# Copy order in step one, and small operations moved to GpSimd in step two, of a graph-attention kernel

**Profiler page.** How to read it: one execution, slowest core, us unless ns; L and a number is a source line. 1 busy time by engine, 2 the same in 40 slices (tenths; PEclk the granted TensorE clock), 3 DMA queues, 4 the chain that set the end, 5 groups by cost and what they waited for, 6 DMA issues and landing times.

```text
span 2346.7 us, 26070 instructions
## 1 busy us (share of the span) xinstructions
PE 2142.3 (91%) x8250; PEld 1378.1 (59%) x8250; DVE 2056.2 (88%) x3825; ACT 1938.7 (83%) x2849; POOL 729.3 (31%) x987
## 2 busy tenths in 40 slices
PE   7599999999999998998899999999999999999975
PEld 4377677777777676543356555555555555555554
DVE  5699999999999998238869999999999999999995
ACT  5899999999999996257379889889889889889844
POOL 2133443344334433002223232232232332332332
PEclk9699999999999999999999999999999999999987
DMA  7245544554455543332322121221121121122242
GB/s 255 76 111 133 111 98 108 124 111 110 99 123 111 121 94 77 102 98 43 53 53 55 51 45 49 51 57 37 51 58 36 51 58 42 48 56 51 46 117 68
DMA packets 85166, 190.03 MB, mean 81 GB/s; under 512 B 12193, under 2 KB 65056, under 8 KB 85024
## 3 DMA queue, kind: packets, MB, share of 16 engines
q0 software_dynamic: 26208, 61.37, 16.8%
q1 hardware_dynamic: 56496, 125.48, 16.1%
q10 hardware_dynamic: 2320, 1.48, 0.2%
HBM read 154.19 MB, written 34.10 MB: 80 GB/s over the span
## 4 chain that ended last, share of the span: by engine, by line
DVE 48%; PE 24%; ACT 16%; POOL 5%; issue 5%; DMA 0%; SPq 0%; DVEq 0%; ACTq 0%; POOLq 0%
DVE junk L1910 17%; PE bank L1143 11%; ACT junk L1451 6%; DVE logits L2077 6%; DVE small L1954 5%; DVE logits L1946 4%; PE bank L1117 4%; DVE small L1852 3%; POOL small L1736 3%; DVE small L1837 3%; PE bank L1133 2%; ACT logits L1344 2%; PE bank L753 2%; PE bank L1099 2%; PE bank L776 2%
## 5 line engine op out<-in xcount | busy, mean ns | idle before, releaser
L1910 DVE SCALAR_TENSOR_TENSOR junk<-logits,small,expd 128x3327 uint8<-128x3327 f32 x184 | 677.9, 3684 | 4.7
L1143 PE MATMUL bank<-h_aug,turns 128*128 128x256 f32 x2704 | 635.9, 382 | 0.2 <-ACT turns L1473 0.2
L1117 PE MATMUL bank<-both,pair 128*128 128x512 f32 x1352 | 612.3, 597 | 24.3 <-ACT sides L1497 24.2
L1143 PEld LDWEIGHTS bank<-h_aug,turns 128*128 128x128 f32 x2704 | 497.3, 190 | 104.9 <-issue 25.4
L1117 PEld LDWEIGHTS bank<-both,pair 128*128 128x128 f32 x1352 | 251.1, 190 | 309.8 <-issue 261.7
L1117 PE MATMUL bank<-h_aug,both 128*128 128x257 f32 x1352 | 336.7, 398 | 28.0 <-ACT sides L1480 27.7
L1117 PEld LDWEIGHTS bank<-h_aug,both 128*128 128x128 f32 x1352 | 259.1, 198 | 111.0 <-ACT sides L1480 47.3
L1720 POOL TENSOR_TENSOR small<-small 128x1 f32<-128x1 f32 x52 | 14.4, 277 | 881.4 <-DVE small L1979 881.4
L1404 ACT ACTIVATE junk<-expd,small 128x3327 int8<-128x3327 f32 x88 | 270.1, 3069 | 1.5
L1410 ACT ACTIVATE junk<-expd,small 128x3327 int8<-128x3327 f32 x88 | 270.4, 3073 | 0.3
L1133 PE MATMUL bank<-ident,logits 128*128 128x128 f32 x1352 | 193.4, 280 | 61.3 <-DVE logits L2077 51.8
(11 more groups left out here) (250 smaller groups left out, 2972.8 us busy)
## 6 DMA issues: line engine op xcount, KB each, us to landing
both<-adj_turned SPq DMA_DIRECT2D x52, 832.0 KB, 6.6
both<-adj_turned POOLq DMA_DIRECT2D x52, 832.0 KB, 12.0
pair<-adj_turned SPq DMA_DIRECT2D x52, 832.0 KB, 4.5
z<-sides POOLq DMA_DIRECT2D x78, 128.0 KB, 3.2
spread<-sides POOLq DMA_DIRECT2D x26, 128.5 KB, 3.7
turns<-spread SPq DMA_DIRECT2D x26, 128.5 KB, 2.1
attended<-att_out SPq DMA_DIRECT2D x26, 128.0 KB, 1.7
expd<-attended SPq DMA_DIRECT2D x26, 128.0 KB, 2.1
```

The source lines that it names most:

```text
L1117: done = pe.matmul(SX[:, 0:width], half(t, h)[:, bass.ts(jj, P)], rows_of(j), start=(j == 0), stop=(j == T - 1))
L1143: last = pe.matmul(AB[:, 0:D], attT[i % 4][:, b, :], h_aug[:, g + b, 0:D], start=(g + b == 0), stop=(g + b == T - 1))
L1910: chain.did(dve.scalar_tensor_tensor(junk[:, 0:N], logits[t % 3][:, 0:N], col(t, "cand"), expd[t % NE][:, 0:N], ALU.is_gt, ALU.mult, accum ...
```

**Starting point.**

| | us |
|---|---|
| median of 3 | 2347.68 |
| the profiled execution | 2348.52 (span 2346.7) |
| busy: PE / DVE / ACT / POOL | 2142.3 / 2056.2 / 1938.7 / 729.3 |
| busy in 500 to 900 (step one): PE / DVE / ACT / POOL | 369.2 / 377.2 / 376.1 / 161.4 |
| busy in 1700 to 2200 (step two): PE / DVE / ACT / POOL | 483.4 / 480.2 / 449.5 / 150.4 |
| `keep` of two tiles in a row, step one, starts | 512.79, 546.63 |
| `keep` of two tiles in a row, step two, starts | 1703.52, 1746.90 |

**Task.**

```python
h = relu(layernorm(x))                     # x: 3327 x 256, adj: 3327 x 3327
for s in range(2):                         # two steps of the first layer
    logits = (Xa @ W1) @ W2 @ (Xa @ W3).T  # 3327 x 3327, key width 64
    vals = sorted(logits, descending)      # row by row
    k = sum(cumsum(softmax(vals)) < 0.9) + 1
    A = softmax(where(rank < k, logits, -inf))
    Xf, Xb, Xa = Rf @ Xf, Rb @ Xb, A @ Xa  # Rf, Rb: adj + identity, scaled by row and column sums
    Z += Xf @ U1[s] + Xb @ U2[s] + Xa @ U3[s]
x = x + layernorm(h + Z) * gamma + beta
# then a second layer: masked attention with 8 heads over relu(layernorm(x)), added to x
```

**Change tried.** In step one ScalarE copies all four of its chunks of tile t+1 before it counts the ties of tile t-1, the read of the attended rows comes later and for an older tile, and TensorE makes four chunks, one group of the spread, and then three chunks. In step two GpSimd applies the first probe to the bracket and makes the step widths. In both steps GpSimd settles the ties in two operations on negated counts, where it took four before its signal `settled`; the total, a third operation, has a signal of its own.

```diff
@@ TensorE, step one
                             if following:
-                                make_logits(t + 1, (0, 1))
+                                make_logits(t + 1, range(copied))
                             if present:
                                 spread(t, 0)
                             if following:
-                                make_logits(t + 1, (2, 3))
+                                make_logits(t + 1, range(copied, NC))
                             if present:
-                                spread(t, 1)
-                            if following:
-                                make_logits(t + 1, range(4, NC))
-                            if present:
-                                for n in (2, 3, 4):
+                                for n in (1, 2, 3, 4):
                                     spread(t, n)
@@ ScalarE, step two's probe
-                                chain.did(done)
+                                done.then_inc(sem["probed"], 1)
@@ ScalarE, step one
                             if following:
-                                store_logits(t + 1, (0, 1))
+                                store_logits(t + 1, range(copied))
+                            if not present:
+                                read_attended(T - 2)
                             if previous:
                                 count_ties(t - 1)
...
-                            if following:
-                                store_logits(t + 1, range(2, copied))
                             if previous and present:
                                 lift(t - 1)
+                            if t > 1 and present:
+                                read_attended(t - 2)
...
-                            if previous:
-                                read_attended(t - 1)
+                            if not present:
+                                read_attended(T - 1)
@@ GpSimd
                         if not first_step:
+                            chain.did(pool.memset(pair(t, "high", 0), -LN2))
...
+                    def bracket(t):
+                        here, high, deep = pair(t, "point0"), pair(t, "high"), pair(t, "deep")
+                        to_high, to_deep = pair(t, "top"), pair(t, "bottom")
+                        pool.wait_ge(sem["probed"], t + 1)
+                        chain.did(pool.tensor_scalar(col(t, "part"), here[:, 1:2], 0.0, None, ALU.is_gt))
+                        chain.did(pool.tensor_scalar(col(t, "part_up"), here[:, 1:2], 0.0, None, ALU.is_le))
+                        chain.did(pool.tensor_tensor(to_high, here, high, ALU.subtract))
+                        chain.did(pool.tensor_tensor(to_deep, here, deep, ALU.subtract))
+                        chain.wait()
+                        chain.did(pool.tensor_scalar(to_high, to_high, col(t, "part"), None, ALU.mult))
+                        chain.did(pool.tensor_scalar(to_deep, to_deep, col(t, "part_up"), None, ALU.mult))
+                        chain.wait()
+                        chain.did(pool.tensor_tensor(high, high, to_high, ALU.add))
+                        pool.tensor_tensor(deep, deep, to_deep, ALU.add).then_inc(sem["bracketed"], 1)
+                        chain.wait()
+
+                    def make_steps(t):
+                        pool.wait_ge(sem["narrowed"], t + 1)
+                        pool.tensor_scalar(steps_of(t), constants[:, 4:4 + 2 * late], pair(t, "d_bottom", 0), None,
+                                           ALU.mult).then_inc(sem["steps_ready"], 1)
@@ GpSimd, count_needed
-                        chain.did(pool.tensor_scalar(col(t, "count"), col(t, "need"), 1.0, None, ALU.max))
+                        chain.did(pool.tensor_scalar(col(t, "need"), col(t, "need"), 1.0, -1.0, ALU.max, ALU.mult))
+                        chain.did(pool.tensor_scalar(col(t, "negtau"), col(t, "tau"), -1.0, None, ALU.mult))
@@ GpSimd, settle
                         pool.wait_ge(sem["ties_counted"], t + 1)
-                        chain.did(pool.tensor_scalar(col(t, "ties"), col(t, "less"), -1.0, col(t, "beyond"),
-                                                     ALU.mult, ALU.add))
-                        chain.wait()
-                        chain.did(pool.tensor_scalar(col(t, "ties"), col(t, "ties"), 1.0, None, ALU.max))
-                        chain.wait()
-                        chain.did(pool.tensor_scalar(col(t, "count"), col(t, "count"), col(t, "ties"), None, ALU.min))
-                        chain.wait()
-                        pool.tensor_scalar(col(t, "total"), col(t, "count"), col(t, "tau"), col(t, "have"),
-                                           ALU.mult, ALU.add).then_inc(sem["settled"], 1)
+                        chain.did(pool.tensor_scalar(col(t, "negties"), col(t, "less"), col(t, "beyond"), -1.0,
+                                                     ALU.subtract, ALU.min))
+                        chain.wait()
+                        pool.tensor_scalar(col(t, "count"), col(t, "need"), col(t, "negties"), None, ALU.max
+                                           ).then_inc(sem["settled"], 1)
+                        pool.wait_ge(sem["settled"], t + 1)
+                        pool.tensor_scalar(col(t, "total"), col(t, "count"), col(t, "negtau"), col(t, "have"),
+                                           ALU.mult, ALU.add).then_inc(sem["totalled"], 1)
@@ GpSimd, the loop over tiles
                             prepare(t + 1)
+                            if not first_step:
+                                bracket(t + 1)
                         if first_step or t > 0:
                             count_needed(t)
                             settle(t)
+                            if not first_step and t + 1 < T:
+                                make_steps(t + 1)
@@ VectorE, start_search of step two
-                        chain.did(dve.tensor_scalar(mask(t)[:, 0:2], both_points(t), 0.0, None, ALU.is_gt))
-                        chain.did(dve.tensor_scalar(mask(t)[:, 2:4], both_points(t), 0.0, None, ALU.is_le))
-                        chain.did(dve.memset(pair(t, "high", 0), -LN2))
-                        chain.wait()
-                        for k in range(2):
-                            here = pair(t, f"point{k}")
-                            chain.did(dve.copy_predicated(high, mask(t)[:, k:k + 1].to_broadcast([P, 2]), here))
-                            chain.did(dve.copy_predicated(deep, mask(t)[:, 2 + k:3 + k].to_broadcast([P, 2]), here))
-                            chain.wait()
+                        here = pair(t, "point1")
+                        chain.did(dve.tensor_scalar(mask(t)[:, 0:1], here[:, 1:2], 0.0, None, ALU.is_gt))
+                        chain.did(dve.tensor_scalar(mask(t)[:, 1:2], here[:, 1:2], 0.0, None, ALU.is_le))
+                        dve.wait_ge(sem["bracketed"], t + 1)
+                        chain.wait()
+                        chain.did(dve.copy_predicated(high, mask(t)[:, 0:1].to_broadcast([P, 2]), here))
+                        chain.did(dve.copy_predicated(deep, mask(t)[:, 1:2].to_broadcast([P, 2]), here))
+                        chain.wait()
@@ VectorE, bisect
                         if k == 0 and not first_step:
                             narrow(t)
-                            spans(t, pair(t, "d_bottom", 0), 1.0)
                             return
...
+                        if k == 1 and not first_step:
+                            dve.wait_ge(sem["steps_ready"], t + 1)
@@ VectorE, keep and keep_last
                         dve.wait_ge(sem["settled"], t + 1)
-                        chain.did(dve.reciprocal(col(t, "invties"), col(t, "ties")))
-                        chain.wait()
-                        chain.did(dve.reciprocal(col(t, "inv"), col(t, "total")))
+                        chain.did(dve.reciprocal(col(t, "invties"), col(t, "negties")))
+                        chain.wait()
                         chain.did(dve.tensor_scalar(col(t, "sharetau"), col(t, "count"), col(t, "invties"), col(t, "tau"),
                                                     ALU.mult, ALU.mult))
+                        dve.wait_ge(sem["totalled"], t + 1)
+                        chain.did(dve.reciprocal(col(t, "inv"), col(t, "total")))
                         dve.wait_ge(sem["lifted"], t + 1)
```

More of the change, by code:

```diff
@@ L896, in step @@
                 NAMES = ["max", "negmax", "sum", "target", "cand", "mass", "move", "below", "above", "tau",
-                         "invtau", "gt", "have", "need", "count", "n_gt", "ties", "invties", "sharetau", "total", "inv",
+                         "invtau", "gt", "have", "need", "count", "n_gt", "negties", "invties", "sharetau", "total", "inv",
                          "negbig", "less", "half", "halves", "floor", "tail", "side", "limit", "flag", "beyond", "low",
                          "spare", "over_mean", "var", "log_var", "sigma", "shifted", "least", "most", "hop", "rinv",
```

(16 more changed lines are left out.)

**Effect.** The edit saved 1.7% of the run time.

The changed kernel takes 2308.45 us (median of 4, 2307.85 to 2308.68) where the kernel before took 2347.77 us beside it: 39.3 us less, ratio 0.983 with an interval of 0.982 to 0.984. The prediction was 2307 us, in a range of 2292 to 2325. The profiled execution took 2308.43 us.

A forecast was written before the change was run, and what follows sets the result against it. VectorE was taken as the fullest engine in both steps (377 of 400 us, 480 of 500), TensorE close behind in step two. 2347.7 - 25 (step one) - 16 (step two) = 2306.7 us; predicted 2307 us, range 2292 to 2325.

The forecast's parts named there:

- Step one: 1.0 us a tile, about 25 us: Step one: VectorE's maximum no longer waits for ScalarE's last copy, saving 1.0 us a tile, some 25 us over 25 tiles.
- the 2 us that was argued: Step one: with all four copies ahead of the tie count, ScalarE's copies end about 2 us earlier.
- All four copies first, and so they end earlier: Step one: ScalarE's four copies before the tie count end about 2 us earlier, so the maximum's 1.04 us wait goes.
- the masked row is used as soon as it comes: Step one: TensorE already waits 2 us a tile for the masked row, so an earlier row is used at once.
- The tie count may come later: Step one: the count ends about 1.2 us later, but settling and lift still end before VectorE has finished its maximum.
- Step two: 0.88 us on VectorE's path, of which 0.7 would count, about 16 us: Step two: VectorE sheds about 0.88 us of a 43.4 us period; 0.7 us counted, some 16 us over 23 tiles.
- might take part back: Step two: TensorE, with about 1.4 us not busy per tile, may reduce the 0.88 us gain to 0.7 us.
- Dropping a memset and a pair of predicated copies: Step two: VectorE loses these operations, about 0.35 us a tile with their waits.
- The step widths and the wait for the settling: Step two: VectorE loses the step widths, 0.23 us, and its 0.30 us wait for GpSimd's settling.
- The other side: Step two: GpSimd's eight bracket operations hold the search by 3 us a tile, about 2385 us; slower had chance 0.04.
- the prologue and the last tile: The kernel's start and its last tile: unchanged within a microsecond.
- The two terms: The forecast's two savings: 25 us from step one and 16 us from step two.

**Why the prediction was right.**

**The main cause.** Most of the 39.3 us are waits of VectorE, which bounds both steps. In step one its row maximum waited for ScalarE's third and fourth copy of the logits, which stood behind a 3.1 us tie count: 24 waits, 24.9 us between 100 and 900 us. With step one's new order alone these waits are gone, a tile (the time from one masked row to the next) takes 32.19 us where it took 33.15, and the kernel took 2328.06 us beside 2348.52 for the kernel before. That is a little over half of the gain. The rest is step two, 43.38 to 42.74 us a tile, by a shorter chain of small operations on VectorE and GpSimd ahead of the masked row.

**The clock's share.** About 6 us of step one's gain are TensorE's clock. In 10 of 23 tiles before, TensorE's granted clock fell to 0.5 of full speed for some 4 us after TensorE had stood about 2 us for the masked row, and exactly these tiles took 33.46 us or more where the others took about 32.87: the copies came later, and the maximum waited 1.3 us where it waited 0.7. With TensorE's new order alone the clock stayed up, nearly every tile took the shorter time, and the kernel took 2340.36 us beside 2347.44. The other 15.6 us of the 23 tiles came only with ScalarE's new order on top.

**Step one: 1.0 us a tile, about 25 us.** Right in size, and in mechanism but for the clock. The trace shows 0.95 us a tile, and 22.5 us up to the last tile of the step. The copies now end 1.8 us after VectorE's pass begins, where they ended 4.9 us after it (5.5 in the tiles where the clock fell): at least 3.1 us earlier, the length of the tie count, and not the 2 us that was argued. The prediction took the 24.9 us of waits as one thing. It did not see that a quarter of them came with the falls of TensorE's clock, which ScalarE's order alone would not have removed: with that order and TensorE's old one the clock still fell in 10 tiles.

**What bounds step one now.** The prediction said that ScalarE would be nearly without idle time and so stop the gain. ScalarE is as full as VectorE (721 and 719 us busy in 740.7 us of 23 tiles), but the 32.19 us are VectorE's own sequence: between 100 and 900 us it has four waits left, 3.5 us in all.

**All four copies first, and so they end earlier.** This step was incomplete. The prediction looked only at ScalarE's order and took TensorE's for granted. With ScalarE's new order and TensorE's old one, a tile takes 33.80 us, worse than before, and the kernel takes 2348.99 us: all of step one's gain is lost, and step two's is paid away. ScalarE then waits 2.17 us a tile for chunks 2 and 3, which TensorE makes behind a group of the spread. TensorE's new order without ScalarE's gives 32.87 us a tile. Only both give 32.19. That the masked row is used as soon as it comes is borne out: TensorE's wait for it fell from 47.5 to 26.5 us.

**The tie count may come later.** Right. With step one's new order and the old settling in four operations the tile still takes 32.19 us. So the shorter settling gives nothing tile by tile in step one; once, at the end of the step, it gives 0.5 us (29.88 us with the settling alone, 30.37 with the order alone).

**Step two: 0.88 us on VectorE's path, of which 0.7 would count, about 16 us.** The sum came out near, 0.64 us a tile, 14.1 us over 22 tiles, but the reason given for the shortfall was wrong. TensorE, which the prediction thought might take part back (busy for 483 of 500 us before, VectorE for 480), took nothing: VectorE waits once, 0.9 us, between 1200 and 2150 us. The terms were too large. Dropping a memset and a pair of predicated copies gives 0.24 us and not 0.35, because 0.25 us pass from the second mask to the first copy where 0.22 passed with the memset between them. Whether this is the latency of the masks or the new wait for GpSimd's signal was not separated. The step widths and the wait for the settling give 0.47 us and not 0.53. And about 0.08 us a tile are given back beside GpSimd's bracket, as told below.

**The pieces of step two need each other.** The prediction added their prices. With the settling alone a tile takes 43.00 us (0.38 less, 2340.75 us in all); with the bracket and widths alone 43.32 us (0.06 less, 2346.82 us, not to be told from no change), since VectorE then waits 0.67 us for the fourth settling operation where it waited 0.30. Together they give 0.64.

**The other side.** It was feared that GpSimd's bracket would stand behind VectorE's passes and hold the search. Its operations do stand behind them, two of them in this tile for 1.07 and 3.74 us, but the last ends 6 us before the search needs them. The trace of the changed kernel, GpSimd's bracket and VectorE beside it:

```profile
1738.71 1.07 POOL L1722 TENSOR_SCALAR small<-small 128x1 f32<-128x1 f32 x1 [6.94 <-ACT small L1430]
...
1740.06 0.22 DVE L1972 SCALAR_TENSOR_TENSOR small<-small 128x1 f32<-128x1 f32 x1
1740.31 3.71 DVE L1980 SCALAR_TENSOR_TENSOR logits<-logits,small,expd 128x3327 f32<-128x3327 f32 x1
...
1740.36 3.74 POOL L1727 TENSOR_SCALAR small<-small 128x2 f32<-128x2 f32 x1
...
1744.62 0.20 POOL L1731 TENSOR_TENSOR small<-small 128x2 f32<-128x2 f32 x1
```

The section "Who interferes with whom" of the Trainium skill's page "SBUF — State Buffer" says that a VectorE instruction with two SBUF inputs and a GpSimd instruction that reads SBUF contend for a shared port, and that the second to issue is blocked until the first ends. The trace agrees: this GpSimd operation was issued just after VectorE's full-row pass over two inputs and ended 0.08 us after that pass, while the same kind of operation takes 0.2 to 0.35 us where no such pass runs.

**Middle part and end.** The prediction had no term for the middle part, and said that the prologue and the last tile were unchanged within a microsecond. Between the two profiles the middle part, the first tiles of step two and the end together are 3.5 us shorter. The end is 1.9 us of that. Most of it is step two's gain once more: the end took 121.1 us with the settling alone and with the bracket and widths alone, and 122.5 with step one's order alone. The middle part goes with the granted clock in it: over all eight kernels it took 235.6 to 237.4 us at a mean of 0.98 and 237.4 to 239.4 us at 0.96. Why the clock differs there stays open.

**How near the sum came.** That 2307 us lies within 2 us of the measured 2308.45 is in part luck. The two terms promised 41 us, and the tiles they stood for gave 22.5 and 14.1; some 3.5 us came from stretches that the prediction had at nothing.

**What to carry to other kernels.**

When work is moved earlier on one engine, look at the order in which its producer makes that work, and move both: here either order without the other brought 0.3 us a tile or cost 0.65, and both together brought 0.95. Where tiles of equal work differ in length, compare the granted clock in them: here a wait of VectorE for ScalarE was in part a fall of TensorE's clock. Where two chains meet ahead of one instruction (here VectorE's narrowing and GpSimd's settling), shortening one only lengthens the wait for the other, so price the pair and not the pieces. Small operations offloaded to GpSimd beside full-row passes of VectorE can be stretched tenfold and still cost next to nothing (0.08 us a tile here), if the trace shows that their result is due well after they end.

**What the runs showed of the hardware.**

- VectorE's operations beside GpSimd's bracket grow a little. The small combine after the fourth pass takes 0.22 us where it took 0.16, and the following full-row pass 3.70 to 3.71 us where it took 3.68; the kernel with the bracket and the step widths alone shows the same durations. From the start of the combine to the end of this stretch that is 0.08 us a tile. In step one, which has no bracket, the same combine still takes 0.16 us.
- Small instructions taken off a chain freed less here than their durations add up to (0.37 us). A memset of 0.06 us and two predicated copies gave 0.24 us, as 0.25 us still pass from the second mask to the first copy, where 0.10 and 0.12 us lay around the memset.
- In three kernels (the one before, the one with the settling alone, the one with the bracket and widths alone) TensorE's granted clock fell to 0.5 for some 4 us in 10, 9 and 10 of 23 tiles of step one. These tiles took 33.46 us or more, and no other did. In the four kernels with TensorE's new order it fell in no tile of step one. With TensorE's old order and ScalarE's new one it fell in 10 tiles, which were no longer than the rest.
- A wait shown as 0.30 us was worth 0.38 us when it went, since the freed small operation then started before the one ahead of it had ended.
